# Last attention and last feed-forward: where VectorE's roots, ScalarE's evictions and TensorE's turned gates stand in their queues

## The edit

In the attention, ScalarE's evictions of the turned probabilities of step 6 stand ahead of the exponential of step 7, the copies of the experts' high parts stand in front of each step's `keep_heads`, and VectorE does step 5's low heads between the maximum and the subtraction of step 7. The inverse of step 7 is done behind the shift of the logits. TensorE gets 8 matmuls of idle data ahead of the last transposes, 4 ahead of the router and 3 behind it. In the feed-forward, chunk 0's `weigh_gate` stands ahead of the second group's roots; the roots are cut into a beginning and three Newton steps, done behind chunks 4, 5 and 6, and normalising follows behind chunk 6. The second group's transposes, router and routing stand one chunk later each, the routing in four parts instead of three, and the gates are turned behind chunk 15 instead of in chunk 13.

```diff
--- before.py
+++ after.py
@@ -511,6 +511,21 @@
             self.link(dve, vector.scalar_tensor_tensor(out=newton, in0=r, scalar=-0.5, in1=r, op0=ALU.mult, op1=ALU.mult))
             self.link(dve, vector.tensor_tensor(newton, newton, var, ALU.mult))
             self.link(dve, vector.scalar_tensor_tensor(out=r, in0=newton, scalar=1.5, in1=r, op0=ALU.add, op1=ALU.mult))
+
+    def begin_roots(self, dve, i):
+        c, vector = self.c, self.c.nc.vector
+        tiles = slice(i * G, (i + 1) * G)
+        self.link(dve, vector.tensor_scalar(c.var_eps[:, :], c.stats[:, tiles, 1], EPS, None, ALU.add))
+        self.link(dve, vector.tensor_scalar(c.root_bits[:, :], c.var_eps[:, :].bitcast(I32), 1, None, ALU.arith_shift_right))
+        self.link(dve, vector.tensor_scalar(c.rstd[:, tiles].bitcast(I32), c.root_bits[:, :], -1.0, ROOT_GUESS,
+                                            ALU.mult, ALU.add))
+
+    def newton_step(self, dve, i):
+        c, vector = self.c, self.c.nc.vector
+        r, newton = c.rstd[:, i * G:(i + 1) * G], c.newton[:, :]
+        self.link(dve, vector.scalar_tensor_tensor(out=newton, in0=r, scalar=-0.5, in1=r, op0=ALU.mult, op1=ALU.mult))
+        self.link(dve, vector.tensor_tensor(newton, newton, c.var_eps[:, :], ALU.mult))
+        self.link(dve, vector.scalar_tensor_tensor(out=r, in0=newton, scalar=1.5, in1=r, op0=ALU.add, op1=ALU.mult))
 
     def take(self, dve, i, twice=False):
         self.moments(dve, i)
@@ -1132,15 +1147,21 @@
         act.wait_ge(*Y_done.at((i + 1) * Q))
         nc.scalar.activation(yT[:, :], y_bank, ACT.Copy).then_inc(*yT_kept.add())
 
-    def maxima(n):
+    def largest_of(n):
         dve.wait_ge(*S_done.at(n + 1))
         nc.vector.tensor_reduce(neg_max[:, n % 2, :], segments(s_bank.rearrange("p h c -> p (h c)")),
                                 axis=AX.X, op=ALU.max, negate=True).then_inc(*max_ready.add())
+
+    def take_off_largest(n):
         dve.wait_ge(*max_ready.at(n + 1))
         if n >= 2:
             dve.wait_ge(*T_done.at(2 * n - 2))
         nc.vector.tensor_tensor(segments(prob[:, n % 2, :]), segments(s_bank.rearrange("p h c -> p (h c)")),
                                 per_segment(neg_max[:, n % 2, :]), ALU.add).then_inc(*S_read.add())
+
+    def maxima(n):
+        largest_of(n)
+        take_off_largest(n)
 
     def total_of(n):
         dve.wait_ge(*exp_done.at(n + 1))
@@ -1199,6 +1220,9 @@
 
         def keep_output(self):
             keep_output(NG - 1)
+
+        def inverse(self):
+            inverse_of(NS - 1)
 
         def keep_low_heads(self, n):
             keep_low_heads(n)
@@ -1320,6 +1344,7 @@
                     pe.wait_ge(*S_read.at(NS))
                     follow((0, 0, 0), (1, 5, 0))
         if not following:
+            keep_warm(nc, c, next_xt_bank, 8)
             transpose_group(nc, pe, c, next_xt_bank, NG, xh_ready, xt_done)
             return
         follow((4, 1, 3), (5, 5, 4))
@@ -1359,18 +1384,21 @@
         for n in range(NS if following else NS - 1):
             keep_probs(n, 0)
             keep_probs(n, 1)
+            if not following:
+                for m, k in {1: [(0, 0)], 2: [(1, 0)], 3: [(0, 1)], 4: [(1, 1), (0, 2)], 5: [(1, 2)]}.get(n, []):
+                    experts.keep_high(act, m, k)
+                if n == NS - 2:
+                    exponentials(NS - 1)
             keep_heads(n)
             if n + 3 < NS:
                 keep_projection(n + 3, 0)
-            if n + 2 < NS:
+            if n + 2 < NS - (not following):
                 exponentials(n + 2)
             if n + 3 < NS:
                 keep_projection(n + 3, 1)
             if n == Q:
                 keep_output(0)
             if not following:
-                for m, k in {0: [(0, 0)], 1: [(1, 0)], 2: [(0, 1)], 3: [(1, 1), (0, 2)], 4: [(1, 2)]}.get(n, []):
-                    experts.keep_high(act, m, k)
                 continue
             if n == NS - 2:
                 follow((0, 0), (1, 5))
@@ -1398,6 +1426,11 @@
                 add_output(0, y_bank)
                 dve.wait_ge(*out_read.at(1))
                 scales.moments(dve, 0)
+            if n == Q + 1 and not following:
+                largest_of(NS - 1)
+                keep_low_heads(n)
+                take_off_largest(NS - 1)
+                continue
             if n + 2 < NS:
                 maxima(n + 2)
             if n == 0:
@@ -1406,7 +1439,7 @@
                 scales.roots(dve, 0)
                 normalise_group(nc, dve, c, NG, xh_ready, xt_done)
             keep_low_heads(n)
-            if n + 2 < NS - (not following):
+            if n + 2 < NS:
                 totals(n + 2)
         if following:
             add_output(NG - 1, last_turned)
@@ -1415,7 +1448,6 @@
         normalise_group(nc, dve, c, NG, xh_ready, xt_done)
         total_of(NS - 1)
         split_transposed(nc, dve, c, NG, NG % 2, xT_ready, xT_split)
-        inverse_of(NS - 1)
 
     return Stage(nc, tensor, scalar, vector, gpsimd=gpsimd, sync=sync, rest=None if following else Rest())
 
@@ -2118,7 +2150,7 @@
         for k in range(3):
             experts.keep_low(pool, experts.DOWN, k)
         for b in range(CHUNKS):
-            if b == 5:
+            if b == 7:
                 split_lo(1, 1)
             low_part(b)
 
@@ -2199,7 +2231,9 @@
             last.then_inc(*y_turned.add())
 
         pe.wait_ge(*before_it.scores_read)
+        keep_warm(nc, c, c.bank[0], 4)
         router(0, 0)
+        keep_warm(nc, c, c.bank[0], 3)
         gate(0)
         up(0)
         gate(1)
@@ -2217,19 +2251,19 @@
         for a in range(EARLY, CHUNKS):
             gate(a)
             up(a)
-            if a == 6:
+            if a == 7:
                 pe.wait_ge(*before_it.done)
                 transpose_group(nc, pe, c, bank, 1, xh_ready, xt_done)
-            if a == 8:
+            if a == 9:
                 router(1, 1)
-            if a == 13:
-                turn_gates(1)
             if a == 21:
                 turn_output(0)
             for b in spreads(a):
                 spread_gates(b)
             for b in downs(a):
                 down(b)
+            if a == 15:
+                turn_gates(1)
         for b in range(CHUNKS - LAG, CHUNKS):
             down(b)
         turn_output(NG - 1)
@@ -2282,12 +2316,12 @@
             silu_of(a)
             for b in spreads(a - 1):
                 high_part(b)
-            if a == 7:
+            if a == 8:
                 keep_transposed(nc, act, c, bank, 1, 1, xt_done, xT_ready)
                 split_hi(1, 1)
             if a == 10:
                 exponents(1)
-            if a == 13:
+            if a == 15:
                 keep_gates(1)
         for b in spreads(CHUNKS - 1):
             high_part(b)
@@ -2348,6 +2382,7 @@
 
         scales = TokenScales(c, sem)
         ch = shift_logits(0)
+        before_it.inverse()
         before_it.keep_low_heads(6)
         dve.wait_ge(*gates_zero.at(1))
         dve.wait_ge(*e_ready.at(1))
@@ -2369,25 +2404,28 @@
         scales.moments(dve, 1)
         for a in range(EARLY, CHUNKS):
             weigh_up(a)
-            if a == 4:
-                scales.roots(dve, 1)
-                normalise_group(nc, dve, c, 1, xh_ready, xt_done)
-            if a == 9:
+            if a == 10:
                 ch = shift_logits(1)
                 steps = route(1, ch)
-            if a == 10:
+            if a == 11:
                 dve.wait_ge(*e_ready.at(2))
-            if a in (10, 11, 12):
-                for _ in range(min(7, len(steps))):
+            if 11 <= a <= 14:
+                for _ in range(min(5, len(steps))):
                     steps.pop(0)()
-                if a == 12:
+                if a == 14:
                     ch.close()
-            if a == 14:
+            if a == 16:
                 gates_rest(1)
             if a == 22:
                 add_output(0)
             for b in spreads(a):
                 weigh_gate(b)
+            if a == 4:
+                scales.begin_roots(dve, 1)
+            if a in (4, 5, 6):
+                scales.newton_step(dve, 1)
+            if a == 6:
+                normalise_group(nc, dve, c, 1, xh_ready, xt_done)
         add_output(NG - 1)
 
     return Stage(nc, tensor, scalar, vector, gpsimd=gpsimd, sync=sync)
```

## What the kernel has to compute

```python
def _L3_xattn_ref(x, cond, w_q, w_k, w_v, w_out, b_out):   # 16 heads of 64, sequences of 64
    attn = jnp.einsum('bqhd,bkhd->bhqk', q, k) * scale
    attn = jax.nn.softmax(attn, axis=-1)
    out = jnp.einsum('bhqk,bkhd->bqhd', attn, v).reshape(B, Sq, N_HEADS * D_HEAD)
    return out @ w_out + b_out

def _L3_ffn_ref(x, ...):                                   # 8 experts of 176, shared of 352
    scores = jax.nn.softmax(x_flat @ gate_w.T, axis=-1)
    _, topk_ids = jax.lax.top_k(scores, 2)
    w = scores * jax.nn.one_hot(topk_ids, E).sum(axis=1)
    h = jax.nn.silu(g) * u
    out = jnp.einsum('neh,ne->nh', jnp.einsum('nei,ehi->neh', h, experts_down), w)
    shared = jax.nn.silu(x_flat @ shared_gate_w.T) * (x_flat @ shared_up_w.T) @ shared_down_w.T
    return out + jax.nn.sigmoid(x_flat @ shared_expert_gate_w.T) * shared

x = x + _L3_xattn_ref(_layernorm(x), ctx, ...)
x = x + _L3_ffn_ref(_layernorm(x), ...)
```

## Where the time went without the edit

| what | value |
|---|---|
| time, median of 3 runs | 516.48 us (515.27 to 518.3) |
| the profiled execution, its own time | 517.65 us |
| its span, slowest core (core 7) | 516.3 us |
| spans of the 8 cores | 506.9 to 516.3 us |
| mean granted TensorE clock of the cores | 0.949 to 0.976 |
| busy share of the span | PE 90%, DVE 70%, ACT 54%, POOL 32% |
| chain that ended last, by engine | PE 67%, DVE 18%, ACT 7%, issue 4% |

### Profiler output for the unedited kernel

One profiled execution on the slowest core, in us unless ns is written; L12 is line 12 of the kernel. 1 busy time (PEld: TensorE's weight loads), 2 busy tenths in 40 slices (PEclk: granted clock), 3 DMA queues, 4 the chain that ended last, 5 costly groups with the idle time before them and its releaser, 6 DMA issues.

```text
span 516.3 us, 12349 instructions; the slowest of 8 cores (506.9 to 516.3 us)
## 1 busy us (share of the span) xinstructions
PE 463.8 (90%) x5178; PEld 347.7 (67%) x5178; DVE 359.4 (70%) x807; ACT 277.5 (54%) x456; POOL 163.2 (32%) x117
## 2 busy tenths in 40 slices
PE   3979979999899998899989979898989979797996
PEld 3757859989576763465568755495668867575884
DVE  4799783655757718796689953679878887757553
ACT  2445474465455535435777656544777737463452
POOL 2255411424400001221223210044228712553554
PEclk9999989999989669799999998999999979898999
DMA  8800104000000000001220101000231200000000
GB/s 220 255 1 1 31 18 143 1 2 0 2 3 3 3 1 1 0 1 28 67 63 3 43 3 41 0 1 1 62 97 46 69 1 1 1 1 0 1 22 20
DMA packets 7629, 16.24 MB, mean 31 GB/s; under 512 B 1755, under 2 KB 3259, under 8 KB 7318
## 3 DMA queue, kind: packets, MB, share of 16 engines
q1 hardware_dynamic: 7574, 15.45, 9.9%
HBM read 14.93 MB, written 0.52 MB: 30 GB/s over the span
## 4 chain that ended last, share of the span: by engine, by line
PE 67%; DVE 18%; ACT 7%; issue 4%; DMA 2%; POOL 1%; SPq 0%; DVEq 0%; ACTq 0%; POOLq 0%
PE bank L477 6%; PE bank L1861 5%; PE bank L480 5%; PE bank L341 5%; PE bank L479 4%; PE bank L344 4%; PE bank L1078 3%; PE bank L1052 3%; PE bank L1060 2%; DMA woL<-in_L0wo 2%; PE bank L1506 2%; PE bank L1534 2%; DVE xh L436 2%; PE bank L1095 2%; PE bank L2460 2%
## 5 line engine op out<-in xcount | busy, mean ns | idle before, releaser
L1247 POOL TENSOR_TENSOR probL<-probL,invL 128x1024 f32<-128x1024 f32 x16 | 30.4, 1903 | 59.8 <-DVE invL L1152 59.8
L2114 POOL TENSOR_TENSOR h_loM<-hM,h_hiM 126x512 fp32r<-126x512 f32 x28 | 36.0, 1293 | 33.1 <-ACT h_hiM L2253 33.1
L1861 PEld LDWEIGHTS bank<-w2T,hM 128*128 128x128 f32 x288 | 35.7, 197 | 3.3 <-ACT hM L1907 1.4
L1861 PE MATMUL bank<-w2T,hM 128*128 128x128 f32 x288 | 36.2, 281 | 1.0 <-ACT hM L1907 1.0
L1907 ACT ACTIVATE hM<-bank,ahead_scales 128x512 f32<-128x512 f32 x36 | 23.1, 685 | 25.6 <-PE bank L480 25.6
L341 PE MATMUL bank<-ctx,ahead_first 96*128 96x512 f32 x64 | 32.8, 637 | 1.8 <-ACT keys L350 1.7
L2338 DVE TENSOR_TENSOR tM<-bank,siluM 126x512 f32<-126x512 f32 x28 | 19.3, 690 | 20.2 <-PE bank L480 20.0
L1843 POOL TENSOR_TENSOR accM<-accM,partM 128x512 f32<-128x512 f32 x16 | 20.6, 1284 | 39.7 <-DVE partM L1929 39.4
L344 PE MATMUL bank<-ahead_first,ctx 96*128 96x512 f32 x64 | 30.5, 599 | 1.1 <-ACT values L350 1.1
L2247 ACT ACTIVATE siluM<-bank 126x512 f32<-126x512 f32 x28 | 16.7, 598 | 25.3 <-PE bank L480 25.0
L1128 ACT ACTIVATE headT_hiL<-bank 128x512 fp32r<-128x512 f32 x32 | 17.4, 595 | 24.0 <-PE bank L1078 24.0
(11 more groups left out here) (279 smaller groups left out, 1300.8 us busy)
## 6 DMA issues: line engine op xcount, KB each, us to landing
ahead_second<-in_L0w SPq DMA_DIRECT2D x2, 1152.0 KB, 14.0
ahead_second<-in_L3owner SPq DMA_DIRECT2D x1, 661.5 KB, 5.1
ahead_second<-in_L3gate SPq DMA_DIRECT2D x2, 315.0 KB, 3.0
ahead_second<-in_L3up SPq DMA_DIRECT2D x2, 315.0 KB, 3.8
ahead_second<-in_L3down SPq DMA_DIRECT2D x2, 315.0 KB
x<-in_x SPq DMA_DIRECT2D x2, 256.0 KB, 6.5
wqL<-in_L0wq SPq DMA_DIRECT2D x1, 512.0 KB, 4.9
woL<-in_L0wo SPq DMA_DIRECT2D x1, 512.0 KB, 10.2
```

Of the source, the lines that this page charges most:

```text
L1247: nc.gpsimd.tensor_tensor(segments(prob[:, n % 2, :]), segments(prob[:, n % 2, :]), per_segment(inv[:, n % 2, :]), ALU.mult).then_inc(*pro ...
L1861: last = nc.tensor.matmul(y_bank[ex % NY][:, t * D:(t + 1) * D], h[:, (n + j) % NH, t * P:(t + 1) * P], W2[:, 2 * ex + j, :], start=(t == ...
L2114: nc.gpsimd.tensor_tensor(h_lo[:, b % SLOTS, :], h[:, b % 3, :], h_hi[:, b % SLOTS, :].bitcast(F32), ALU.subtract).then_inc(*lo_ready.add())
```

## Forecast, written ahead of the run

TensorE was taken to set the pace, halted three times by the order of VectorE's and ScalarE's work. Savings of 3 + 2 + 1.5 = 6.5 us off 516.5 gave 510.0 us, range 505.5 to 514.0.

## On the chip

Run time stayed within half a per cent, up by 0.41%.

The changed kernel took 518.06 us (median of 20 runs, 516.64 us the lowest), the kernel before 516.70 us on the same chips. The ratio is 1.0041, 95% interval 1.0026 to 1.0057: slower by about 2.1 us (the two medians differ by 1.4 us), where 6.5 us less had been forecast.

A forecast was written before the change was run, and what follows sets the result against it.

The forecast's parts named there:

- VectorE still has this 3.4 us of work inside chunks 4 to 6, so only some 2 us come back: Chunk 4: TensorE idles 3.81 us behind VectorE's roots and normalising; doing these later was to save 2 us.
- The end of the attention gives 3 us: Last attention's end: transposes 1.6 us earlier, full clock some 1 us, shorter logits shift, copies perhaps 0.5 us; together 3 us.
- The gates give a net 1.5 us: Second group's gates: the 3.66 us halt goes, late eviction and remainder before chunk 14's spread cost 1.5 us.
- The forecast's other side: Halts merely move to VectorE, chunk 16 stalls over 3 us, lower clock, 15 spare matmuls: 519.5 us; chance of slower 0.04.

## Looking back

### Why the prediction was wrong

**Main cause.** In the changed kernel TensorE's queue has the second group's transposes ahead of chunk 7's spreads and down products, and the rows that they wait for are ended by VectorE only behind chunk 6. TensorE stood still for 4.17 us, in which two spreads and two down products could have been done, and then ran at a granted clock of 0.57 for 4 us (traced core). With nothing but the transposes moved behind those products the kernel took 513.08 us instead of 518.06, 0.9938 of the kernel before (0.9916 to 0.9961): the change is then a gain of 3.2 us. By chunk 7 the change was 5.9 us ahead, two chunks later 0.2 us behind (means over the eight cores). With 14 spare matmuls in the halt instead, which keep the clock up and do no work, the stretch between those chunks took 10.3 us instead of 12.7, and with the transposes moved 8.6: somewhat over half of the price of the halt was the lower clock behind it.

**The step that failed: "VectorE still has this 3.4 us of work inside chunks 4 to 6, so only some 2 us come back".** The halt of 3.81 us at chunk 4 was to shrink by that much once the roots stood in pieces. Instead halts of 0.40, 1.48 and 4.17 us took its place, 6.05 us in all. Two errors were in it.
- The size. Cut in three, roots and rows took about 6.3 us of VectorE's time (0.6 for the beginning, 1.5 for each of the first two Newton steps, 0.6 for the third, 2.1 for the rows) and not 3.4. The first two steps and the rows ran into GpSimd's subtraction of a chunk's low part, which didn't exist yet when the roots stood ahead of chunk 0: 1.15 us instead of 0.16, twice, and 2.10 instead of 1.12. With GpSimd's subtraction cut to 8 columns (low parts left out) in both kernels, they took 510.55 us without the change and 507.55 with it, a gain of 0.6% by the change (ratios 0.9833 and 0.9895 to the kernel before). That run also has the low parts ready sooner, so it doesn't price the collisions alone; it shows that GpSimd's subtraction has a part in the loss.
- The queue. The forecast followed VectorE up to chunk 6 and never asked which instruction of TensorE waits for the rows. Before the change the rows were ready 3.8 us ahead of their transposes (444.18 and 447.94, core 7). Afterwards the transposes came first, and all behind them waited too: the spreads, whose inputs were ready by 444.5, started at 447.68 (core 2). In the kernel before:

```profile
443.06 1.12 DVE L436 TENSOR_SCALAR xh<-x,stats,rstd 128x128 f32<-128x128 f32 x4
...
447.94 0.60 PE L445 MATMUL bank<-ident,xh 128*128 128x128 f32 x4
```

**"The end of the attention gives 3 us".** The two mechanisms named were seen in the trace: the halt of 2.25 us fell to 0.21, the shift of the logits from 1.72 to 0.19 us, and chunk 4 started 2.2 us earlier over all cores. One step of it was wrong to the good side: the normalised rows on VectorE, which were to stay and hold the transposes to a gain of 1.6 us, came 1.1 us earlier themselves, and the transposes 2.6. The size was wrong to the bad side: alone, this part took 516.02 us (ratio 0.9988, 0.9965 to 1.001), and 1.1 us was left of it at the end of the trace. Here the gain ahead of two unchanged halts wasn't all kept: with this part alone the halts were as long as before (3.81 and 3.66 us), but between chunks 4 and 18 the cores worked 12.0 us at the lower clock level instead of 8.5. What part of the 2.2 us the evictions, the shift, the copies and the spare matmuls each have was not separated.

**"The gates give a net 1.5 us".** The halt of 3.66 us was to go, and some 1.5 us to be paid for the late turn; these two figures alone would give 2.2. Measured, this part cost 2.0 us between chunks 13 and 18. The waiting time was foreseen well enough in kind: TensorE waits 1.57 us for the remainder of the gates at chunk 16. But instead of one halt of 3.66 us there are five of 0.65 to 1.57 us, 4.8 us in all against 4.3 before (0.63 and 3.66, the first ahead of chunk 13), since each of the routing's four pieces has one small operation that meets a GpSimd subtraction (1.12 to 1.27 us instead of 0.17 to 0.19). Over all cores the idle time between chunks 13 and 18 rose from 3.66 to 4.93 us, while the lower clock lasted 3.0 us instead of 4.3. By an estimate, the four further stops explain most of the rest. The matmuls before and behind a stop start 1.13 and 0.34 us apart (464.78, 465.91, 466.25) instead of 0.23 each, which is 0.28 us more than the 0.73 us of idle time shown, so four stops make 1.1 us. With three pieces and the gates turned in chunk 14 the ratio was 1.0039, the same as with four. So this part is a failed gain, as large in the trace as the whole measured loss; it is smaller than the 5.3 us that the place of the transposes was worth.

**The forecast's other side** had the right end (slower, 519.5 us) for reasons that were right only in part. That the halts are merely moved on to VectorE did happen, in chunks 4 to 7, where VectorE was busy for 9.58 of 10 us. But it put the time down to a stall of over 3 us on the late gates at chunk 16, which was 1.57 us, and to the 15 spare matmuls. Of these the last three held the first gate product 0.4 us longer; no run leaves them out.

### What to carry to other kernels

When work is moved later in one engine's queue, look up who waits for it, and where that instruction stands in its own queue: what is ready behind it goes ahead of it. Small VectorE operations that are spread between the chunks of a pipeline meet GpSimd's work for a chunk again and again; here they were cheap in one block ahead of GpSimd's first subtraction (0.16 us each), and dear in pieces behind it (up to 1.27 us). A trace of eight cores tells where a gain goes: compare halts and time at the lower clock stretch by stretch, and only where both kernels stand at the same work.

### What the hardware showed

VectorE's operations don't all stand still for GpSimd. In the changed kernel, core 2, all of these start while GpSimd subtracts (458.72 to 460.02):

```profile
458.72 1.30 POOL L2146 TENSOR_TENSOR h_loM<-hM,h_hiM 126x512 fp32r<-126x512 f32 x1 [0.31 <-ACT h_hiM L2287]
458.90 0.18 DVE L2334 COPY logitsM<-bank 128x36 f32<-128x36 f32 x1
459.12 0.19 DVE L2337 TENSOR_REDUCE topM<-logitsM 128x4 f32<-128x32 f32 x1
459.35 0.72 DVE L2338 TENSOR_TENSOR shiftedM<-logitsM,topM 128x32 f32<-128x32 f32 x1
```

The copy out of PSUM (the memory that matmuls write) and the reduction with one input take their usual 0.18 and 0.19 us; the subtraction with two inputs in SBUF (the memory of the other operands) ends at 460.07, when GpSimd has ended. The Trainium skill, SBUF — State Buffer, section "SBUF: two separate sides", says that VectorE and GpSimd share a pair of ports that the first to start holds for its whole instruction, and that a VectorE operation in a mode that uses both ports, or with two SBUF inputs beside a GpSimd operation that reads SBUF, is shut out by it. For two inputs the trace agrees with that rule: such operations took 0.7 to 1.2 us instead of 0.16 to 0.19. A tensor-scalar operation with one tensor input in SBUF was held as well: the sum for the sigmoid, 4 columns, took 1.27 us beside the next subtraction, and the four rows 2.10 us instead of 1.12. What tells it from the reduction, and whether it runs in a mode with both ports, no run here shows.

```profile
462.94 1.30 POOL L2146 TENSOR_TENSOR h_loM<-hM,h_hiM 126x512 fp32r<-126x512 f32 x1 [2.92 <-ACT h_hiM L2287]
462.98 1.27 DVE L2345 TENSOR_SCALAR sigmoid<-eM 128x4 f32<-128x4 f32 x1
```

Leaving the collisions out gave more than their own length: with GpSimd's subtraction cut, the kernel before fell by 5.4 us (ratio 0.9895), though its three collisions on the traced core between 457 and 470 us add up to 3.0 us (1.26, 1.13 and 1.14 us instead of 0.19 each). The traces, as means over the cores, show two parts: TensorE's idle time fell by 3.1 us, and the lower clock cost it 2.0 us less. Of the idle time 0.6 us is one halt near the end, where TensorE waits for a low part and not for VectorE:

```profile
511.18 0.50 PE L2190 MATMUL bank<-h_hiM,down_hi_M 126*128 126x512 f32 x1 [0.63 <-POOL h_loM L2114]
```
